# Attention ahead of the code additions, zero spreads beside it, and convolution weights split later, in a one-core adaLN feed-forward block

**Trace summary.** How to read it: one execution, slowest core, us unless ns; L and a number is a source line. 1 busy time by engine, 2 the same in 40 slices (tenths; PEclk the granted TensorE clock), 3 DMA queues, 4 the chain that set the end, 5 groups by cost and what they waited for, 6 DMA issues and landing times. The chain is left out here.

```text
span 490.7 us, 6750 instructions
## 1 busy us (share of the span) xinstructions
PE 463.7 (95%) x2037; PEld 370.7 (76%) x2037; DVE 391.3 (80%) x594; ACT 285.3 (58%) x533; POOL 340.6 (69%) x276
## 2 busy tenths in 40 slices
PE   4799999999999999999999999999999789999997
PEld 3668888878887888887788887876677567777775
DVE  3499999989999899999988999895699776262431
ACT  4567687657666766666766656655568744243210
POOL 1877897669999878999977998885478893110000
PEclk9999999999999999999999999999999979999999
DMA  8464553340000002000002000020100001011112
GB/s 324 154 214 131 166 174 102 162 171 2 1 1 1 1 1 87 0 2 0 0 3 87 33 0 1 1 86 1 65 2 0 1 1 43 22 44 43 65 43 86
DMA packets 11172, 28.45 MB, mean 58 GB/s; under 512 B 1248, under 2 KB 1504, under 8 KB 9856
## 3 DMA queue, kind: packets, MB, share of 16 engines
q1 hardware_dynamic: 10992, 27.76, 16.1%
q10 hardware_dynamic: 144, 0.26, 0.2%
HBM read 23.82 MB, written 4.19 MB: 57 GB/s over the span
## 5 line engine op out<-in xcount | busy, mean ns | idle before, releaser
L899 DVE SCALAR_TENSOR_TENSOR acc<-psum,kc,acc 128x512 f32<-128x512 f32 x336 | 235.6, 744 | 17.8 <-PE psum L422 16.0
L422 PE MATMUL psum<-mixed,wgu 128*128 128x512 f32 x896 | 246.6, 393 | 2.5 <-DVE wd L961 2.5
L422 PEld LDWEIGHTS psum<-mixed,wgu 128*128 128x128 f32 x896 | 166.1, 188 | 39.8 <-DVE wd L961 3.3
L434 PE MATMUL psum<-hid,wd 128*128 128x512 f32 x448 | 140.1, 397 | 9.8 <-POOL hid L799 9.1
L811 POOL TENSOR_TENSOR resid<-resid,part 128x512 f32<-128x512 f32 x112 | 145.0, 1294 | 2.1 <-ACT part L599 2.0
L587 ACT ACTIVATE acc<-psum,kc 128x512 f32<-128x512 f32 x112 | 77.0, 687 | 67.4 <-PE psum L422 57.1
L793 POOL TENSOR_TENSOR acc<-acc 128x512 f32<-128x512 f32 x56 | 73.9, 1320 | 53.5 <-ACT acc L577 52.2
L434 PEld LDWEIGHTS psum<-hid,wd 128*128 128x128 f32 x448 | 84.2, 190 | 31.7 <-issue 7.3
L910 DVE SCALAR_TENSOR_TENSOR resid<-psum,kc,resid 128x512 f32<-128x512 f32 x112 | 83.0, 743 | 0.0
L599 ACT ACTIVATE part<-psum,kc 128x512 f32<-128x512 f32 x112 | 76.6, 684 | 2.3 <-PE psum L434 2.3
L799 POOL TENSOR_TENSOR hid<-acc,hid 128x512 fp32r<-128x512 f32 x56 | 72.6, 1296 | 0.7 <-ACT hid L592 0.7
(11 more groups left out here) (102 smaller groups left out, 323.8 us busy)
## 6 DMA issues: line engine op xcount, KB each, us to landing
load<-codes SPq DMA_DIRECT2D x22, 256.0 KB, 3.3
resid<-codes SPq DMA_DIRECT2D x20, 256.0 KB, 3.2
load<-x_rows SPq DMA_DIRECT2D x4, 1024.0 KB, 6.0
resid<-x_phase SPq DMA_DIRECT2D x4, 1024.0 KB, 4.8
out<-part SPq DMA_DIRECT2D x16, 256.0 KB, 2.0
load<-lora_a SPq DMA_DIRECT2D x1, 1024.0 KB, 4.8
load<-k_raw SPq DMA_DIRECT2D x4, 256.0 KB, 3.6
load<-lora_b SPq DMA_DIRECT2D x1, 1024.0 KB, 4.8
```

The lines of the kernel that those rows point to most:

```text
L422: last = pe.matmul(t, wgu_v[:, it, kind, g, :], mixed_v[:, tb % 2, half, g, :], start=(half == 0), stop=(half == 1))
L434: last = pe.matmul(t, wd_v[:, it, c, :], hid[:, u % HBUF, half, :], start=(half == 0), stop=(half == 1))
L899: dve.scalar_tensor_tensor(a, bank(name, u, g), sgu[:, u % IT, kind, g:g + 1], a, ALU.mult, ALU.add).then_inc(freed["dve"], 1)
```

**Starting point.**

| | before |
|---|---|
| median of three runs | 492.47 us |
| the profiled execution's own time | 492.53 us |
| its span | 490.7 us |
| PE busy | 463.7 us (95%) |
| DVE busy | 391.3 us (80%) |
| ACT busy | 285.3 us (58%) |
| POOL busy | 340.6 us (69%) |

**Task.**

```python
# layer 1: attention over 8 small matrices gives each sample its own 32x32 mix
h   = gelu(gelu(cond_128 @ W0 + b0) @ W1 + b1)
att = softmax(h @ W2 + b2)                          # 64 x 8
agg_w = einsum('bk,koi->boi', att, weight)          # 64 x 32 x 32
x1  = einsum('boi,bih->boh', agg_w, x) + (att @ bias_k)[:, :, None]
# 4-bit gated feed-forward: (codes - zeros) * scales, groups of 128
x2  = x + (silu(x1 @ gate) * (x1 @ up)) @ down      # 512 -> 1792 -> 512
# layer 2: grouped convolution (9 taps) + c @ c_weight.T + fside, then a linear
# layer with LoRA terms, added to x2
y   = conv1d(x2, weight2, groups=4) + ctx + fside
out = x2 + y @ kernel + bias + lora(y, gate)
```

**Change tried.** The attention's own chain is put ahead: DVE adds no codes before it, and the load of `start` is split so that the first matmul needs only the first 193 columns. The remaining zero spreads of the first two tiles stand in the ring behind `att` and ahead of all mixing. For block 0 DVE places `blocks` itself, by one product with a 0/1 pattern (`quarter`), in place of four copies on ACT; the bias row is the last matmul of a mix instead of the first, and ACT makes its high half ahead of the second down codes. The convolution weights are loaded later, into another buffer, and split at u = 28 (block index 2) instead of ahead of step 0.

```diff
 AHEAD = 2
-CODES_FIRST = 3
 MIX_AT = 7
...
 
+CONVW_AT = 2 * IT
 LORA_A_AT, LORA_B_AT = UNITS - 11, UNITS - 6
...
 
+FIRST = 128 + B + 1
 START = dict(w0=128, emb=B, b0=1, w1=128, b1=1, w2=KX, b2=KX, cw=128, fside=1, sel=128, own=B // 4, one=B)
 CONV_W = 3 * P
-KEEP = dict(ident=128, delta=32, wmix=32 * KX, gate=4 * GB, gate_a=GB, delta_a=R // 4, sgu=IT * 2 * G, sd=C * IT, bias=C, bk=32)
+KEEP = dict(ident=128, delta=32, wmix=32 * KX, gate=4 * GB, gate_a=GB, delta_a=R // 4, sgu=IT * 2 * G, sd=C * IT, bias=C, bk=32, quarter=4)
 
...
     add("dve", "ctx")
-    codes(2)
-    add("dve", "att")
-    codes(CODES_FIRST)
+    codes(1)
+    add("att", "att")
+    codes(3 * AHEAD)
     for c in range(G):
         add("dve", "mix", 0, c)
-        codes(1)
-    codes(3 * AHEAD)
     for u in range(STEPS):
...
             return acc_f[0:rows, a:b]
-        conv_f = acc_f[:, 704:704 + CONV_W]
+        conv_f = load[:, 512:512 + CONV_W]
         att_own = acc_f[0:B, 1088:1088 + (B // 4) * KX].rearrange("b (n k) -> b n k", k=KX)
...
 
-        start_in, keep_in, zeros_in, conv_in = sem("start_in"), sem("keep_in"), sem("zeros_in"), sem("conv_in")
+        first_in, start_in, keep_in, zeros_in, conv_in = sem("first_in"), sem("start_in"), sem("keep_in"), sem("zeros_in"), sem("conv_in")
         codes_in = [sem(f"codes_in{s}") for s in range(SLOTS)]
...
 
-            sp.dma_start(acc_f[:, 0:START_W], start).then_inc(start_in, 16)
+            sp.dma_start(acc_f[:, 0:FIRST], start[:, 0:FIRST]).then_inc(first_in, 16)
+            sp.dma_start(acc_f[:, FIRST:START_W], start[:, FIRST:]).then_inc(start_in, 16)
             sp.dma_start(kc[:, :], keep).then_inc(keep_in, 16)
...
             load_codes(1)
-            sp.dma_start(conv_f, conv).then_inc(conv_in, 16)
             for it in range(2, IT):
...
                     is_freed(sp, "zero", IT - 1, 1)
+                    sp.dma_start(conv_f, conv).then_inc(conv_in, 16)
                 sp.dma_start(resid[:, tb * BB:(tb + 1) * BB, :, :],
...
             sp.dma_start(la_f, lora_a).then_inc(la_in, 16)
+            sp.wait_ge(conv_lo, 1)
             sp.dma_start(k_f(0), k_raw[:, 0:512]).then_inc(k_in, 16)
...
                     pe.wait_ge(rows_in, 16 * (tb + 1))
+                    pe.wait_ge(blocks_ready, tb + 1)
+                for n in range(4):
+                    pe.matmul(t[:, n * P:(n + 1) * P], xrow[:, n, c * P:(c + 1) * P], blocks[:, n, :],
+                              start=(n == 0), stop=False)
+                if c == 0:
                     pe.wait_ge(ab_lo, tb + 1)
-                    pe.wait_ge(blocks_ready, tb + 1)
-                pe.matmul(t, onesr[:, :], abr[:, :], start=True, stop=False)
-                for n in range(4):
-                    last = pe.matmul(t[:, n * P:(n + 1) * P], xrow[:, n, c * P:(c + 1) * P],
-                                     blocks[:, n, :], start=False, stop=(n == 3))
-                last.then_inc(filled, 1)
+                pe.matmul(t, onesr[:, :], abr[:, :], start=False, stop=True).then_inc(filled, 1)
 
...
                 if kind == "hid" and at[0] == 0:
-                    pe.wait_ge(start_in, 16)
+                    pe.wait_ge(first_in, 16)
                     pe.matmul(claim("hid", 0)[:, 0:B], first("w0"), first("emb"),
...
                     is_freed(pe, "hid", 0)
+                    pe.wait_ge(start_in, 16)
                     pe.matmul(claim("hid", 1)[:, 0:B], first("w1"), hid_t[:, 0, :],
...
             act.activation(soft[0:1, 3:4], blocks[0:1, 0, 0:1], ACT.Gelu).then_inc(warm, 1)
-            act.wait_ge(start_in, 16)
+            act.wait_ge(first_in, 16)
 
...
                 is_filled(act, name, u, 0)
-                if u == 0 and kind == 1:
-                    act.wait_ge(conv_lo, 1)
                 if u >= 2:
...
                 act.wait_ge(agg_ready, tb + 1)
-                if tb == 0:
-                    act.wait_ge(warm, 3)
-                if tb:
-                    act.wait_ge(filled, place[("mix", tb - 1, G - 1)] + 1)
+                act.wait_ge(filled, place[("mix", tb - 1, G - 1)] + 1)
                 for j in range(4):
...
                     is_filled(act, "hid", at[0])
+                    if at[0]:
+                        act.wait_ge(start_in, 16)
                     act.activation(hid_t[:, at[0], :], bank("hid", at[0])[:, 0:B], ACT.Gelu,
...
                     keep_down(at[0])
-                elif kind == "att":
-                    bias_hi(0)
-                    place_blocks(0)
+                    if at[0] == 0:
+                        bias_hi(0)
                 elif kind == "mix":
                     mixed_hi(0, at[1])
-            act.wait_ge(conv_in, 16)
-            act.activation(convw[:, 0, :], conv_f, ACT.Copy).then_inc(conv_hi, 1)
             for u in range(STEPS):
                 tb, it = divmod(u, IT)
+                if u == CONVW_AT:
+                    act.wait_ge(conv_in, 16)
+                    act.activation(convw[:, 0, :], conv_f, ACT.Copy).then_inc(conv_hi, 1)
                 second_layer_first(u)
...
             for (kind, *at), _ in ring[:place["gate", 0, 0]]:
-                if kind == "zero" and at[1] < 2:
+                if kind == "zero" and at[1] < 2 and at != [0, 0]:
                     split_codes(*at)
...
                     dve.tensor_copy(att_rows[:, :, :].rearrange("p n k -> p (n k)"), bank("att")[:, 0:P])\
-                       .then_inc(freed["dve"], 1)
+                       .then_inc(freed["att"], 1)
                     is_freed(dve, "att")
...
                     dve.tensor_reduce(agg[:, 0:4, :], terms, AX.X, ALU.add).then_inc(agg_ready, 1)
+                    dve.wait_ge(agg_ready, 1)
+                    dve.wait_ge(warm, 3)
+                    dve.wait_ge(memsets, 1)
+                    dve.tensor_tensor(
+                        blocks[:, :, :].rearrange("p n (j o) -> p n j o", j=4),
+                        agg[:, 0:4, :].unsqueeze(2).to_broadcast([P, 4, 4, S]),
+                        kept("quarter").unsqueeze(1).unsqueeze(3).to_broadcast([P, 4, 4, S]),
+                        ALU.mult).then_inc(blocks_ready, 1)
+                    split_codes(0, 0)
                 elif kind == "mix":
                     mixed_lo(0, at[1])
-            dve.wait_ge(conv_hi, 1)
-            dve.tensor_tensor(convw[:, 1, :], conv_f, convw[:, 0, :], ALU.subtract).then_inc(conv_lo, 1)
 
...
                     select_gates()
+                if u == CONVW_AT:
+                    dve.wait_ge(conv_hi, 1)
+                    dve.tensor_tensor(convw[:, 1, :], conv_f, convw[:, 0, :], ALU.subtract).then_inc(conv_lo, 1)
                 if u == TURN_AT - 1:
...
         sd=phase_cols(d["L0_ffn_down_s"]).transpose(2, 1, 0),
-        bias=phase_cols(d["L1_ffn_bias"]).T, bk=d["L0_cond_bias_k"])
+        bias=phase_cols(d["L1_ffn_bias"]).T, bk=d["L0_cond_bias_k"],
+        quarter=np.repeat(np.eye(4, dtype=np.float32), R, axis=0))
     guw = np.stack([d["L0_ffn_gate_w"], d["L0_ffn_up_w"]]).reshape(2, G, P, IT, P).transpose(3, 2, 0, 1, 4)
```

More of the change, by code:

```diff
@@ L132, in ffn_block_kernel @@
     place = {tile: n for n, (tile, _) in enumerate(ring)}
-    turns = {"act": 0, "dve": 0, "act2": 0, "dve2": 0}
+    turns = {"act": 0, "dve": 0, "act2": 0, "dve2": 0, "att": 0}
     freed_at = []
@@ L247, in ffn_block_kernel @@
         filled = sem("filled")
-        freed = {name: sem(f"freed_{name}") for name in ("act", "dve", "act2", "dve2")}
+        freed = {name: sem(f"freed_{name}") for name in ("act", "dve", "act2", "dve2", "att")}
         memsets = sem("memsets")
```

**After the run.** The kernel needs nearly the same time, 0.36% less.

| | before | after |
|---|---|---|
| median | 492.38 us | 490.34 us |
| runs | 9, 492.19 to 492.61 | 9, 490.21 to 491.9 |
| ratio, 95% interval | | 0.9964 [0.9954, 0.9974] |
| span of the profiled execution | 490.7 us | 490.1 us |
| time of the profiled execution | 492.53 us | 491.9 us |

The kernel is 2.04 us (0.4%) faster. The executions of the changed kernel fall into two groups, seven from 490.21 to 490.45 us and two at 491.81 and 491.9, and the profiled one is of the second (upper) group, so it shows the gain and, right behind it, a loss of 1.5 us that most executions do not have.

What follows compares the result with a forecast made beforehand. The first token block is bounded by a chain through the attention network and POOL, later blocks by DVE. Sum: 492.47 - 2.0 (chain's head earlier) + 0.3 (split at u = 28) = 490.8 us, range 489.7 to 491.8.

Steps and rivals of the forecast that it cites:

- The main cause: First token block: bias row and POOL's chain behind it, up to the first down tile, come about 2.0 us earlier.
- The head's two terms: Chain's start: no code additions before the softmax's reciprocal, about 1.3 us saved; first matmul waiting for part of the load, 0.7.
- The excess that was not to count: Mixing stage, first block: gains 3 to 4 us, but what exceeds 2.0 only lengthens DVE's wait at the first down tile.
- The mis-sized term: At u = 28: the convolution split's 0.61 us come back on DVE, which has little slack; counted as 0.3 us lost.
- The way to a slower kernel: ACT's high bias half waits for down codes' load, POOL starts no earlier, split costs 0.61 us: 493.1 us; slower 0.04.

**Why the prediction was right.**

The forecast was 490.8 us, faster, and the kernel takes 490.34.

**The main cause, as forecast: the chain from the attention network through POOL starts 2.0 us earlier, and its end releases the first down tile.** POOL's first bias operation starts at 9.96 us in place of 11.99, the product of step 0 at 29.46 in place of 31.47, the first down tile at 32.86 in place of 34.89, DVE's step 2 at 34.06 in place of 36.10, and the kernel ends 492.38 - 490.34 = 2.04 us earlier. From the mixing weights to the product POOL works without a pause, and between the bias operation and the mixing weights it has one wait of 0.74 us for ACT, before and after; so what moves the start moves the end by about as much. Two runs bear this out, when the faster groups of their executions are compared. With the start load whole again the product began 0.98 us later, the kernel took 491.35 us and the gain shrank by about 0.85 us. With the code additions back ahead of the softmax it began 1.27 us later, the kernel took 491.88 us and the gain shrank by about 1.4 us; 7 of its 11 executions were slower still, by 1.5 us, which is taken up below.

**The head's two terms.** Forecast were 1.3 us for the code additions, read from a wait, and 0.7 for the split load, an estimate for which no row was given. The wait between softmax and reciprocal fell from 1.38 us to 0.03, and the first matmul came 0.70 us earlier. The rest of the load, which the second network layer needs, cost nothing: that layer's matmul came 0.69 us earlier too (5.66 to 4.97). That 0.7 was met exactly is in part luck: with the load whole again in the changed kernel the first matmul came 0.97 us later.

**Two terms that the forecast left out, and that cancel.** It let the head's 2.0 us pass through POOL unchanged. But the bias row's low half took 1.47 us in place of 1.26, beside DVE's new product that places `blocks` (12.42 to 13.11 us), and POOL's mixing weights took 15.07 us in place of 15.26, because the convolution split no longer stands beside them. So the 2.03 us at the bias operation were 1.82 at the mixing weights and 2.01 at the product. The forecast counted taking this split from the start only among what DVE would spend waiting; 0.19 us of it lie on POOL's chain. With the split back ahead of step 0 POOL's additions took 2.16 us, the product came 0.19 us later and the kernel took 490.73 us, about 0.2 us of gain less. That DVE's placing product is what lengthens the low half is argued from the overlap; no run takes it away.

**The excess that was not to count.** The forecast said that the mixing stage would gain 3 to 4 us and that all above 2.0 would turn into DVE's wait at the first down tile. The stage gained 3.57 us by DVE's first addition (25.24 to 21.67), and DVE's wait grew from 0.48 to 2.01 us. Leaving out most of POOL's mixing weights for two blocks took that wait away and brought the changed kernel to between 488.74 and 490.58 us: POOL did hold the gain back. How much lies behind it is not one number, because without POOL as the limit executions of one kernel spread over 1.8 us. The same omission in the kernel before brought 492.48 to 491.83 us.

**The mis-sized term: the split at u = 28.** The forecast added 0.3 us for it, as it took DVE for the engine that sets the pace to the end and has little slack. Traced with the clock undisturbed, the lead over the kernel before went from 2.07 to 1.93 us in that step, was back to 2.02 in the next and 2.08 later on: it cost nothing at the end. In that part of the kernel TensorE has less slack than DVE: from 200 to 300 us of the kernel before TensorE is busy for 98.64 us and DVE for 95.57, and through the split's step TensorE ran without a wait and lost 0.04 us. What the split lengthened was a POOL operation beside it (1.70 us in place of 1.30), and that is absorbed as well. These 0.3 us are most of the distance between 490.8 and 490.34; another 0.09 are the kernel before, 492.38 here and 492.47 in the forecast.

**The way to a slower kernel did not come about.** ACT's high half of the bias, now queued behind the first down codes, started at 12.07 us, right when POOL's product for it was done (9.96 + 2.08 = 12.04), after 0.36 us in which ACT stood idle, so the queue cost nothing.

**What the forecast did not see.** The longer wait leaves TensorE standing for 2.13 us in place of 0.64, and in the profiled execution its granted clock then fell to 0.50 from about 34 to 37 us, which took DVE 1.5 us: the lead shrank from 2.02 to 0.51 us within one step. Two of nine executions lie 1.5 us above the rest. That the fall makes this upper group fits every trace there is: the traced upper executions of the kernel with the load whole again (493.0 us, TensorE stood 2.10 us) and of the one with the split back ahead of step 0 (492.3 us, 1.94 us) show a clock of 0.50 behind the same wait, and the traced lower execution with the code additions first (491.84 us, 1.73 us) shows 1.00. The length of the wait alone does not decide it: with the code additions first, 7 of 11 executions were of the upper group. With the wait filled by matmuls the profiled execution kept the full clock, yet one of five still took 491.77 us, so something else may bring an execution there, and that stays open. None of 45 executions of the kernel before is in such a group; they took 492.19 to 493.0 us. The Trainium skill, TensorE: Matmul & The Clock Gate, "What's actually happening", says that the clock is gated by recent activity and has the two levels seen here; it also says that the moment of a change does not depend on the kernel's start, by which it would differ between executions. The trace agrees on the levels (0.50 and 1.00); when the fall comes in executions that were not traced, no run here shows.

**What to carry to other kernels.**

Follow the late engine back to the first thing that it does without a pause: here POOL's 15 us of work ahead of its first urgent product made a start 2.0 us earlier worth 2.0 us at the end, and a mixing stage 3.57 us shorter worth no more than that. An operation moved to another place costs what it delays there, which may be an operation of another engine beside it. Ask in each stage anew which engine has no slack. A gain ahead of a wait that stays makes that wait longer, and a longer wait of TensorE can cost clock behind it, in part of the executions only.

**What the runs showed of the hardware.**

- **DVE and POOL can lengthen each other when both read two operands from SBUF.** The split of the convolution weights (128x384, both inputs in SBUF) took 0.55 us with POOL idle, in the kernel before without most of POOL's mixing weights. At u = 28 it started together with POOL's product and took 0.55 us too, while the product took 1.70 us in place of 1.30. At the start, beside POOL's mixing weights, it took 0.61 us in the kernel before and 0.95 us in the changed kernel with the split put back; POOL's pair of additions beside it took 2.17 and 2.16 us in place of 1.98. So which of the two is lengthened, and by how much, was not the same each time. The first bias operation of POOL (8x512) took 2.08 us in every kernel here, while DVE made its own mixing terms from two SBUF inputs (9.91 to 11.13 us in the changed kernel); the later ones of that form took 1.04 us in the kernel before. The Trainium skill, SBUF — State Buffer, "Who interferes with whom", says that a DVE instruction with two SBUF inputs contends with a GpSimd instruction that reads SBUF; the trace agrees, with these numbers. The 1.04 us that the first bias operation takes longer lie on the chain that set the end, before and after; no run takes them away.
- **TensorE's clock after a wait.** In profiled executions the granted clock fell to 0.50 behind a wait of 2.13 us (changed kernel), of 2.10 (load whole again) and of 1.94 (split back ahead of step 0), and stayed at 1.00 behind one of 1.73 us (code additions first) and of 0.64 (kernel before). Later, at 390 us, TensorE stands 4.27 us in the changed kernel, the granted clock is 0.50 from 394 to 398 us, and the eight matmuls behind the wait take 3.75 us where eight of the same kind at 385.69 took 2.08; the kernel before does the same there (4.28 us, 3.75).
